# A four-layer graph kernel: per-tile signals around z3 in the last layer, and a last store in two transfers

## The diff under test

- `l3_p2` signals after each of its two tiles (its semaphore now counts 2 per batch), and the row sum of a tile waits for that tile alone.
- z3 is signalled per tile, and its high copy z3h is made as two 128x256 copies, each signalled, where it was one 128x512 copy.
- `l3_p1` starts when the first tile of z3h is there, and waits for the second ahead of the second matmul of its first product.
- The low half z3l still waits for both tiles of z3h.
- The last batch is stored as two transfers of one tile each, each waiting for its tile; the others stay one transfer of 256 KB.

```diff
+            def store_tiles(b):
+                for m in range(KN):
+                    sp.wait_ge(s_xo, b.count(KN, m + 1))
+                    sp.dma_start(out_d[b.number(), :, m, :], xo[:, b.slot(2), m, :]).then_inc(stored[b.slot(2)], 16)
...
-                (store, -6), (load_adj, -1), (store, -5), (store, -4), (store, -3), (store, -2), (store, -1),
+                (store, -6), (load_adj, -1), (store, -5), (store, -4), (store, -3), (store, -2), (store_tiles, -1),
...
-            def product(out, lhs, rhs, k_tiles, rhs_last=False, low_ready=None):
+            def product(out, lhs, rhs, k_tiles, rhs_last=False, low_ready=None, next_ready=None):
...
                     for k in range(k_tiles):
+                        if (n, k) == (0, 1) and next_ready:
+                            next_ready()
                         last = mm(out, lhs(k)[l], rhs(k)[r], n == 0 and k == 0, n == 2 and k == k_tiles - 1)
...
                                    low_ready=at_first(m, lambda: ready(pe, s_all, b)))
-                last.then_inc(s_p2mm, 1)
+                    last.then_inc(s_p2mm, 1)
...
             def l3_p1(b):
-                ready(pe, s_z3h, b)
+                pe.wait_ge(s_z3h, b.count(KN, 1))
                 for m in range(KN):
                     last = product(tiles(A3)[:, m, :], lambda k: (alh[:, k, cut(m)], all_[:, k, cut(m)]),
                                    lambda k: (z3h[:, k, :], z3l[:, k, :]), KN, True,
-                                   at_first(m, lambda: ready(pe, s_z3l, b)))
+                                   at_first(m, lambda: ready(pe, s_z3l, b)),
+                                   at_first(m, lambda: pe.wait_ge(s_z3h, b.count(KN, KN))))
...
             def l3_y2h(b):
-                reuse(act, s_p2mm, b)
+                if b.follows(1):
+                    act.wait_ge(s_p2mm, b.count(KN, 0))
...
             def l3_z3h(b):
-                ready(act, s_z3, b)
                 reuse(act, s_p1mm, b)
-                copy(z3h[:, :, :], z3).then_inc(s_z3h, 1)
+                for k in range(KN):
+                    act.wait_ge(s_z3, b.count(KN, k + 1))
+                    copy(z3h[:, k, :], z3[:, k, :]).then_inc(s_z3h, 1)
...
             def l3_row_sum(b):
-                ready(dve, s_p2mm, b)
                 for m, ps in enumerate((A3, B3)):
+                    dve.wait_ge(s_p2mm, b.count(KN, m + 1))
                     last = v.tensor_scalar(rsum[:, m:m + 1], ps[:, F:F + 1], EPS_SUM, None, ALU.add)
...
             def l3_z3(b):
                 ready(dve, s_rrec, b)
                 for m, ps in enumerate((A3, B3)):
-                    last = v.scalar_tensor_tensor(z3[:, m, :], ps[:, 0:F], rrec[:, m:m + 1], z3[:, m, :],
-                                                  ALU.mult, ALU.add)
-                last.then_inc(s_z3, 1)
+                    v.scalar_tensor_tensor(z3[:, m, :], ps[:, 0:F], rrec[:, m:m + 1], z3[:, m, :],
+                                           ALU.mult, ALU.add).then_inc(s_z3, 1)
...
             def l3_z3l(b):
-                    ready(pool, s_z3h, b)
+                    pool.wait_ge(s_z3h, b.count(KN, KN))
```

More of the change, by code:

```diff
@@ L388, in _ @@
             drain = [
-                (store, -6), (load_adj, -1), (store, -5), (store, -4), (store, -3), (store, -2), (store, -1),
+                (store, -6), (load_adj, -1), (store, -5), (store, -4), (store, -3), (store, -2), (store_tiles, -1),
             ]
             steps_of(sp, stages, fill, drain)
-            for s in stored:
-                sp.wait_ge(s, 16 * B // 2)
+            sp.wait_ge(stored[0], 16 * B // 2)
+            sp.wait_ge(stored[1], 16 * (B // 2 + KN - 1))
         @block.tensor
@@ L1339, in l3_z3l @@
                 if b.at_ends():
-                    ready(dve, s_z3h, b)
+                    dve.wait_ge(s_z3h, b.count(KN, KN))
                     low(z3l[:, :, :], z3, z3h[:, :, :]).then_inc(s_z3l, 1)
```

## The program it belongs to

```python
Xw = X @ Wv + bv
e = leaky_relu(Xw @ aw_j [:, None] + Xw @ aw_i + ab)      # per pair of nodes
alpha = A * exp(e)
transition = alpha / (sum(alpha, axis=-1) + 1e-12)
H, Xk = 0, X
for k in range(3):
    H = H + Xk @ Wk[k] + bk[k]
    Xk = transition @ Xk
x = layernorm(x + relu(H))
```

## Where the time went without the edit

| What | Value |
| --- | --- |
| Median of 3 runs | 927.78 us (927.4 to 929.16) |
| Profiled execution, its own time | 930.54 us |
| Its span in the trace | 928.8 us |
| TensorE busy, matmuls | 893.5 us (96%) |
| VectorE busy | 768.2 us (83%) |
| ScalarE busy | 694.2 us (75%) |
| GpSimd busy | 577.4 us (62%) |
| Chain that ended last, by engine | PE 91%, DVE 5%, ACT 1%, POOL 1%, DMA 1%, issue 1% |
| Granted TensorE clock, 40 slices | 9 tenths or more in all but the last, 7 |
| Granted clock from 918 to 922 us | 1.00 |
| The last store, 256 KB | 2.0 us from issue to landing, its data moving from 927.0 to 927.9 us |

### Profiler output for the unedited kernel

The page is one execution under the profiler, slowest core; times in us unless marked ns, Lnnn a source line. Parts: engine busy times, 40 slices in busy tenths (PEclk is TensorE's granted clock), DMA queues, the critical chain, the costliest instruction groups (busy, mean ns, idle before and its releaser), DMA issues.

```text
span 928.8 us, 20825 instructions
## 1 busy us (share of the span) xinstructions
PE 893.5 (96%) x6628; PEld 846.9 (91%) x6628; DVE 768.2 (83%) x3219; ACT 694.2 (75%) x1606; POOL 577.4 (62%) x699
## 2 busy tenths in 40 slices
PE   5899999999999999999999999999999999999875
PEld 4789999999999999999999999999999999999764
DVE  4779888888988888898888889888888988888774
ACT  3577877777877778787777878777787777777642
POOL 2555666766666676666667666666766666665421
PEclk9999999999999999999999999999999999999997
DMA  7111011111101111110111111011111101100000
GB/s 275 35 36 35 12 36 47 47 47 47 47 12 36 46 48 47 47 47 13 36 46 48 46 47 46 13 36 46 47 47 47 44 15 36 35 25 12 12 12 23
DMA packets 20668, 38.92 MB, mean 42 GB/s; under 512 B 2640, under 2 KB 3152, under 8 KB 20560
## 3 DMA queue, kind: packets, MB, share of 16 engines
q1 hardware_dynamic: 20560, 37.60, 13.1%
HBM read 29.21 MB, written 8.39 MB: 40 GB/s over the span
## 4 chain that ended last, share of the span: by engine, by line
PE 91%; DVE 5%; ACT 1%; issue 1%; DMA 1%; POOL 1%; SPq 0%; POOLq 0%; ACTq 0%; DVEq 0%
PE bank L399 86%; PE bank L425 3%; PE bank L418 2%; DMA xt<-in_xt 1%; DVE norm_bn L942 1%; DVE t L1206 0%; DVE bank L1308 0%; DVE qv L1227 0%; DVE ul L961 0%; ACT x L692 0%; DVE y L1315 0%; DVE r1l L961 0%; DVE w3l L961 0%; DVE y L1299 0%; ACT bank L803 0%
## 5 line engine op out<-in xcount | busy, mean ns | idle before, releaser
L1432 POOL TENSOR_TENSOR norm_va<-norm_mv,eps_ln 128x2 f32<-128x2 f32 x96 | 32.9, 355 | 157.0 <-DVE norm_mv L949 156.9
L1439 POOL TENSOR_TENSOR norm_rstd<-norm_va,root 128x2 f32<-128x2 f32 x128 | 88.6, 700 | 3.4
L692 ACT ACTIVATE x<-t,norm_shift,norm_rstd 128x256 f32<-128x256 f32 x128 | 70.0, 594 | 20.0 <-DVE norm_shift L956 18.3
L961 DVE TENSOR_TENSOR zl<-bank,zh 128x256 fp32r<-128x256 f32 x64 | 27.1, 424 | 66.0 <-ACT t L692 65.6
L399 PE MATMUL bank<-w3h,x3th 128*128 128x258 f32 (+1 forms) x256 | 72.8, 367 | 2.5 <-DVE y L1315 2.2
L399 PE MATMUL bank<-w3l,x3th 128*128 128x258 f32 (+1 forms) x256 | 67.3, 344 | 0.0
L399 PE MATMUL bank<-w3h,x3tl 128*128 128x258 f32 (+1 forms) x256 | 67.2, 344 | 0.0
L692 ACT ACTIVATE x<-qv,norm_shift,norm_rstd 128x256 f32<-128x256 f32 x64 | 35.0, 595 | 41.0 <-DVE norm_shift L956 41.0
L1421 POOL TENSOR_TENSOR all<-al,alh 128x512 fp32r<-128x512 f32 x30 | 38.9, 1298 | 43.0 <-ACT alh L692 43.0
L803 ACT ACTIVATE bank<-bank,cols 128x256 f32<-128x256 f32 x128 | 51.6, 443 | 16.8 <-PE bank L399 16.8
L692 ACT ACTIVATE y<-bank 128x512 f32<-128x512 f32 x64 | 38.1, 598 | 30.2 <-PE bank L399 30.0
(11 more groups left out here) (209 smaller groups left out, 3585.7 us busy)
## 6 DMA issues: line engine op xcount, KB each, us to landing
xm<-in_xm SPq DMA_DIRECT2D x32, 257.0 KB, 2.7
at<-in_at SPq DMA_DIRECT2D x32, 256.0 KB, 3.0
xt<-in_xt SPq DMA_DIRECT2D x32, 256.0 KB, 4.0
out<-xo SPq DMA_DIRECT2D x32, 256.0 KB, 3.3
w_raw<-in_w SPq DMA_DIRECT2D x1, 768.0 KB, 6.9
x<-in_w_l SPq DMA_DIRECT2D x1, 512.0 KB, 3.4
w_raw<-in_w SPq DMA_DIRECT2D x1, 512.0 KB, 5.7
xo<-in_w SPq DMA_DIRECT2D x1, 512.0 KB, 5.8
```

The costliest lines, as they stand in the source:

```text
L692: return nc.scalar.activation(out, src, ACT.Identity, **kw)
L961: return v.tensor_tensor(out, whole, f(high), ALU.subtract)
L1432: g.tensor_tensor(norms[n].va[:, :], norms[n].var, (eps_quarter if n == 1 else eps_ln)[:, :], ALU.add).then_inc(norms[n].s_va.sem, 1)
L1439: g.tensor_tensor(norms[n].rs[:, :], norms[n].var if n == HIDDEN else norms[n].va[:, :], root[:, :], ALU.pow).then_inc(norms[n].s_rs.sem, 1)
```

## Forecast, written ahead of the run

The prediction took TensorE to bound the middle and the chain through the last layer to count in the drain. It summed -0.35 + 0.15 - 0.4 = -0.6 us, forecasting 927.1 us, range 925.7 to 928.6.

## Measured

About level: a run takes 0.26% less time than it did.

The changed kernel takes 925.56 us (median of 12 runs) against 927.62 us for the kernel before (median of 12). The ratio is 0.9974, 95% interval 0.9965 to 0.9983: faster by 2.1 us by the medians and 2.4 us by the ratio (1.6 to 3.2 us by its interval), where 0.6 us was forecast. The profiled execution took 926.79 us.

What follows compares the result with a forecast made beforehand.

Steps and rivals of the forecast that it cites:

- The step that failed: Middle of the kernel, 470 to 880 us: TensorE bounds, busy 407.2 of 410 us, so the change shortens nothing that ends last.
- about 0.1 us of the 0.23 goes: Last batch: the first row sum can run under the second tile's products, saving about 0.1 us of 0.23.
- The chain through z3 in the last batch: Drain, last batch: row sum 0.1 us shorter, one 0.39 us copy following z3 in place of 0.64; together 0.35 us less.
- the earlier first product: Last batch: the first product starts earlier, but the next term waits for z3l, which needs both copies; nothing more gained.
- The loss in the batch before: Batch before the last: copies start behind ScalarE's normalisation of x; two take 0.78 us for 0.62, a loss of 0.15.
- The last store: After the last tile: only 128 KB remains to be stored, half of 256 KB moving for about 0.85 us; saves about 0.4.
- The steady part: Middle of the kernel: ScalarE's extra 0.2 us per batch should be absorbed; only small shifts either way.
- The clock: Drain: the larger uncertainty; it fell to 0.50 for 905 to 914 us and was 1.00 again from 918 us.
- the strongest way to slower: Last p2 and p1: moved idle time keeps the low clock on, about 0.9 us for each, giving 928.9 us.
- The 2.82 us: Twelve products of p1: taken as 2.82 us at the low clock, against 1.92 us at the full one.

## Review

### Why the prediction was wrong

The forecast was 927.1 us, 0.6 us under the kernel before, with a chance of 0.12 that the gain passes 0.2%. The change gained 2.1 us by the medians, 0.26% by the ratio, and 925.56 us lies just below the range of 925.7 to 928.6 us.

**The main cause was not in the sum at all.** In the drain, the row sums of the third-last batch stand in VectorE's list just ahead of `ul`, the subtraction that forms the low half of layer 1's u in the last batch, which TensorE waits for. Before, `ul` began 0.06 us after a GpSimd addition (y <- y, bk_sum) and took 1.75 us, where the same subtraction took 0.66 us one batch earlier; these rows are of the kernel before:

```profile
852.30 0.66 DVE L961 TENSOR_TENSOR ul<-u,uh 128x512 fp32r<-128x512 f32 x1
...
878.45 1.27 POOL L1496 TENSOR_TENSOR y<-y,bk_sum 128x512 f32<-128x512 f32 x1
878.51 1.75 DVE L961 TENSOR_TENSOR ul<-u,uh 128x512 fp32r<-128x512 f32 x1
```

And these are of the changed kernel:

```profile
877.00 0.68 DVE L972 TENSOR_TENSOR ul<-u,uh 128x512 fp32r<-128x512 f32 x1
877.00 1.83 POOL L1506 TENSOR_TENSOR y<-y,bk_sum 128x512 f32<-128x512 f32 x1
```

Signalling the row sums per tile ended them 0.07 us earlier against the products; both instructions then started together, VectorE went first, and TensorE's wait for `ul` fell from 1.51 to 0.38 us, which put it 1.13 us ahead. That the 0.07 us was just enough to turn the order round was luck; nothing in the forecast aimed at it. The row sums' part alone brought 1.2 us (926.45 against 927.66). Moving `ul` one place ahead of the row sums in the kernel before, with nothing of the change, brought 2.2 us (925.44). Putting a 0.17 us reciprocal ahead of `ul` in the changed kernel gave the wait of 1.51 us back and cost 1.7 us (927.27 against 925.56).

**The step that failed** was the statement that between 470 and 880 us the change shortens nothing that ends last, with "about 0.1 us of the 0.23 goes" for the row sums in the last batch alone. The row sums of the third-last batch, and most of TensorE's wait for `ul` behind them, lie inside that stretch, from 878.4 us on. The reason given was that TensorE is busy for 407.2 of the 410 us; of the 2.8 us left, 1.2 are this wait. So the term was put at nothing, and it was 1.13 us. As a duration the 0.1 us was nearly right (0.07 us). What was missed is which instruction stands behind the row sums in the in-order list, and that it raced an instruction of another engine. The profile before showed it: the chain had 1.68 us of `ul` from 878.60, over two and a half times the 0.66 us of the same operation at 852.3. A duration that far above its own kind was the sign to look for.

**The chain through z3 in the last batch** was forecast at 0.35 us shorter. From the row sum behind the last product of p2 (alpha y2) to the start of z3l, the low half of z3, it took 2.03 us before (916.91 to 918.94) and 1.75 after (913.36 to 915.11). The gain is 0.28 us, nearly right: 0.07 by the row sum and 0.21 by the copies. As forecast, the earlier first product brought nothing, since the next term waited for z3l. What followed took the gain away again in the profiled execution, by the clock (below): from that row sum to VectorE's next step behind p1 (alpha z3) it was 3.99 us before (916.91 to 920.90) and 4.09 after (913.36 to 917.45).

**The loss in the batch before**, forecast at 0.15 us because z3's copies start behind ScalarE's normalisation, is 0.09 us: z3l starts 1.64 us after that normalisation before (899.08 to 900.72) and 1.73 after (896.45 to 898.18). It did not reach TensorE, which took up z3l 2.49 us after it before (at 901.57) and 2.48 after (at 898.93): before, the products ahead of that term ended later than z3l did, at a granted clock of 0.67.

**A small gain was overlooked.** At 860 us ScalarE copies z3 just ahead of normalising x, and it had been idle before z3 was whole. These rows are of the kernel before:

```profile
859.27 0.63 ACT L692 ACTIVATE z3h<-y 128x512 fp32r<-128x512 f32 x1 [0.88 <-DVE y L1299]
859.81 1.08 ACT L692 ACTIVATE x<-t,norm_shift,norm_rstd 128x256 f32<-128x256 f32 x2
```

And these are of the changed kernel:

```profile
857.70 0.75 ACT L701 ACTIVATE z3h<-y 128x256 fp32r<-128x256 f32 x2 [0.54 <-DVE y L1310]
858.36 1.08 ACT L701 ACTIVATE x<-t,norm_shift,norm_rstd 128x256 f32<-128x256 f32 x2
```

The first tile's copy starts while VectorE still makes the second. Ahead of this step the changed execution is 1.25 us ahead (z3 starts at 858.37 and 857.12), behind it 1.45 us (x at 859.81 and 858.36): 0.2 us.

**The last store** was forecast at 0.4 us less. From the start of the last normalisation to the end it took 3.63 us before (925.17 to 928.8) and 3.28 after (921.72 to 925.0): 0.35 us. The transfers of the last stretch took 1.7 us to landing for each 128 KB (the median of the two), and 2.0 us for the 256 KB.

**The steady part** kept its time, as forecast: the same GpSimd instruction (sq <- sq) starts at 60.75 us before and 59.58 after, and near the end of the steady part at 817.68 and 816.52, so nothing was won or lost in between.

The terms outside the row sums add up to 0.21 - 0.09 + 0.35 + 0.2, 0.7 us in all; with 0.07 for the last row sum and the 1.13 us at `ul` that makes 1.9 us, and the measured ratio allows 1.6 to 3.2 us. The kernel with z3, its copies and the store changed but the row sums left as they were took 927.62 us, no less than the kernel before by the medians, with a ratio of 0.9993 (0.9984 to 1.0003). This interval holds 0.7 us and holds zero too, so the times do not show these terms.

**The clock** came out in part as feared. The forecast named as the strongest way to slower that the low clock holds on through the last p2 and p1, at about 0.9 us each. The last p2 ran at full clock in both kernels of the profiled pair. In the last p1 the kernel before had 1.19 us for the eight products from z3l on (919.69 to 920.88), at a granted clock of 1.00. In the changed kernel the clock had been back at 1.00 from 910 us and fell again at 916.5 us, in the midst of them; and in the kernel with only z3 and the store changed, all eight ran at 0.50, the lower of its two levels. These are the eight in the chain of waits (start us, us, what), first of the changed kernel, then of that one:

```profile
915.86 1.57 PE bank L404 x8
```

```profile
914.86 2.09 PE bank L404 x8
```

So the fall cost 0.38 and 0.90 us. With the reciprocal ahead of `ul` in the changed kernel the eight took 1.55 us. In the three kernels without the changes to z3 and its copies (the kernel before, the one with the row sums alone, the one with `ul` moved), all twelve products of this p1 took 1.92 to 1.95 us in the profiled executions. With one profiled execution of each kernel this does not show that the changes to z3 cause it, but it could explain why their 0.7 us is not seen in the times. The 2.82 us that the forecast took for a p1 at the low clock were in part at the full one: the granted clock was 0.67 from 900.7 to 901.6 us and 0.50 only after that.

Earlier in the drain the clock went the other way: 905 to 914 us had 0.50 before and 0.74 after. This, with the 1.16 us that came from the fill, is part of the pair's 3.8 us, so the pair of traces is not the measure of the change. The spread of the times goes with the clock too: the changed kernel's twelve runs go from 922.6 us at a granted clock of 0.994 to 926.98 at 0.989. Whether the change shifts the clock's share on average stays open. The two kernels that moved only `ul`'s place moved the time by about 0.6 us more than their traces account for. The mean of the runs' granted clock was 0.990 in each of the three kernels in which `ul` was blocked (29, 11 and 12 runs), and 0.991, 0.992 and 0.992 in the three in which it was not (12, 12 and 5), so part of what moving `ul` gave may have come by the clock; no run tells the two apart.

### What to carry to other kernels

Before costing a change, compare each chain instruction's duration with others of its own kind: one that is far longer with no idle time before it is probably blocked by another engine, and its place in the order can then be worth more than the change. Where VectorE and GpSimd both read two SBUF operands in a drain, put the one that TensorE waits for clearly ahead, by its place in the list; a lead of 0.01 us is luck, and any later edit can lose it. The same sign still stands in the changed kernel: VectorE's x2ml, a 128x256 instruction with the median 0.48 us over its 64 executions, took 1.54 us at 863.41, on the chain that ended last, 0.04 us behind the start of a GpSimd addition (sq <- sq), and in the kernel before 1.53 us at 864.87. The difference of about 1.05 us is as large as the one that decided this case; no run tried to win it. A signal that comes 0.1 us earlier is to be followed through the next instruction of the in-order engine, whatever layer that one belongs to.

### What the runs showed of the hardware

Where VectorE's subtraction `ul` and GpSimd's addition y <- y, bk_sum met, both with two operands in SBUF, the tie was decided for VectorE in both kernels where the starts were within 0.01 us (877.00 and 877.00; 875.28 and 875.29), and for GpSimd where it led by 0.06 us (878.45 and 878.51; 874.68 and 874.74) or 0.20 us (874.65 and 874.85). For x2ml against sq <- sq a lead of 0.04 us decided for GpSimd. The blocked `ul` ended 0.54 to 0.55 us after the addition's end in the two with the lead of 0.06 us, and 0.55 us after it in the third (876.47 against 875.92), so a later start inside the addition cost nothing more: the end followed the other engine's. When GpSimd was the blocked one, its addition ended 1.15 us after the subtraction's end (878.83 against 877.68), where it takes 1.27 us alone. The Trainium skill, SBUF — State Buffer, section "SBUF: two separate sides", calls the shared pair "an **exclusive lock**, not a bandwidth split"; these ends agree: the first is never longer, and the blocked one ends after the first's end by its own time less 0.12 to 0.14 us.
